# A GNN layer on one core: the head in eight pieces of x, with the batch-norm shift on GpSimd and x plus h by accumulating DMAs

**Trace summary.** The page is one execution under the profiler, slowest core; times in us unless marked ns, Lnnn a source line. Parts: engine busy times, 40 slices in busy tenths (PEclk is TensorE's granted clock), DMA queues, the critical chain, the costliest instruction groups (busy, mean ns, idle before and its releaser), DMA issues.

```text
span 1243.2 us, 20726 instructions
## 1 busy us (share of the span) xinstructions
PE 971.9 (78%) x6178; PEld 749.8 (60%) x6178; DVE 1091.8 (88%) x1488; ACT 630.8 (51%) x1405; POOL 875.1 (70%) x851
## 2 busy tenths in 40 slices
PE   0006788888888888888888888888888888888894
PEld 0005565766666665767666766657666677667572
DVE  7937799999999999999999999999999989999972
ACT  4502455454545555555545455555545465555543
POOL 6467777777777777777777777777777777777300
PEclk9998899899999999899999899999999989999996
DMA  8351445454444444444544444444544444444300
GB/s 250 152 161 52 136 126 143 120 156 123 141 130 132 136 125 138 122 141 124 151 127 133 125 135 136 124 138 125 154 117 145 134 127 136 125 136 124 100 21 7
DMA packets 173442, 159.53 MB, mean 128 GB/s; under 512 B 19811, under 2 KB 151411, under 8 KB 173411
## 3 DMA queue, kind: packets, MB, share of 16 engines
q1 hardware_dynamic: 146819, 104.66, 28.7%
q0 software_dynamic: 26592, 54.51, 15.7%
HBM read 148.81 MB, written 10.29 MB: 128 GB/s over the span
## 4 chain that ended last, share of the span: by engine, by line
DVE 59%; issue 15%; PE 13%; DVEq 5%; ACT 4%; POOL 3%; DMA 2%; ACTq 0%; SPq 0%; POOLq 0%
DVE zM L751 16%; DVE MM L759 16%; DVE S L780 9%; PE MT L952 5%; POOL S L491 3%; DVE oT L802 3%; PE MT L950 3%; DVE S L775 2%; PE DN L959 2%; PE DN L961 2%; DVEq L852 2%; DVEq L785 2%; DVE st L814 1%; DVE OH L742 1%; ACT MM L511 1%
## 5 line engine op out<-in xcount | busy, mean ns | idle before, releaser
L491 POOL DMA_INDIRECT S<-hn_rows,gidx x831 | 842.6, 1014 | 269.6 <-issue 252.3
L959 PE MATMUL DN<-OH,ex 128*128 128x128 f32 x1662 | 329.2, 280 | 13.7 <-DVE S L780 13.6
L961 PE MATMUL DN<-OH,S 128*128 128x128 f32 x1662 | 325.2, 278 | 0.0
L959 PEld LDWEIGHTS DN<-OH,ex 128*128 128x128 f32 x1662 | 256.8, 195 | 22.4 <-DVE S L780 22.4
L961 PEld LDWEIGHTS DN<-OH,S 128*128 128x128 f32 x1662 | 256.2, 195 | 0.0
L751 DVE TENSOR_TENSOR_SCAN zM<-cap,MM,zM 128x1920 f32<-128x1920 bf16 (+1 forms) x56 | 234.0, 4179 | 9.9 <-PE zM L939 6.1
L952 PE MATMUL MT<-MM,negI 128*128 128x512 f32 (+1 forms) x444 | 232.2, 606 | 0.0
L759 DVE TENSOR_TENSOR_SCAN MM<-cap,zM 128x1920 f32<-128x1920 bf16 (+1 forms) x56 | 230.2, 4110 | 0.0
L565 ACT ACTIVATE ex<-MT 128x512 f32<-128x512 f32 x222 | 120.0, 567 | 141.1 <-PE MT L952 141.1
L950 PEld LDWEIGHTS MT<-ident,MM 128*128 128x128 f32 x831 | 105.6, 149 | 132.9 <-issue 107.8
L939 PE MATMUL zM<-ident,MM 128*128 128x128 f32 x831 | 120.4, 290 | 61.3 <-ACT MM L554 60.6
(11 more groups left out here) (106 smaller groups left out, 869.9 us busy)
## 6 DMA issues: line engine op xcount, KB each, us to landing
S<-in_edge_attr SPq DMA_DIRECT2D x55, 960.0 KB
cap<-cap_row SPq DMA_DIRECT2D x56, 480.2 KB, 3.9
S<-hn_rows,gidx POOLq DMA_INDIRECT x831
xw<-xh_rows SPq DMA_DIRECT2D x56, 64.0 KB, 1.8
hw<-hn_rows SPq DMA_DIRECT2D x56, 64.0 KB
out_rows<-res SPq DMA_DIRECT2D x56, 64.0 KB
S<-in_x SPq DMA_DIRECT2D x4, 768.0 KB, 7.3
xh_rows<-S SPq DMA_DIRECT2D x4, 768.0 KB, 3.9
```

What stands on the lines that cost most here:

```text
L491: gp.indirect_dma_start(S[:, c.row, j, :], None, hn_dram[:, :], bass.IndirectOffsetOnAxis(ap=gidx[:, c.slot, j:j + 1], axis=0)).then_inc(s ...
L959: pe.matmul(DN[:, 0:P], ex[:, c.par, j, :], OH[:, c.par, j, :], start=(j == 0), stop=(j == c.tiles - 1), skip_group_check=True)
L961: ins = pe.matmul(DN[:, P:2 * P], S[:, c.msg, j, :], OH[:, c.par, j, :], start=False, stop=(j == c.tiles - 1), skip_group_check=True)
```

**Timings so far.**

- median of 3 runs: 1245.34 us (1243.49 to 1245.37)
- profiled execution: time 1245.0 us, span 1243.2 us, mean granted clock 0.958
- busy, share of the span: VectorE 88%, TensorE matmuls 78%, GpSimd 70%, weight loads 60%, ScalarE 51%
- DMA over the span: 159.53 MB, mean 128 GB/s
- first gather starts: 68.99 us after the span's start

**Reference program.**

```python
h = relu(layernorm(x))                        # (6250, 128), eps 1e-5
# the layer, with h as its input:
hn = relu((h - bn_mean) * rsqrt(bn_var + 1e-5) * bn_weight + bn_bias)
msg = relu(hn[src] + edge_attr) + 1e-7        # (106250, 128)
logits = msg * t
ex = exp(logits - segment_max(logits, dst)[dst])
denom = segment_sum(ex, dst)
agg = segment_sum(msg * ex / (denom[dst] + 1e-16), dst)
y = (agg + hn) @ W1 + b1
y = relu(layernorm(y) * ln_weight + ln_bias) @ W2 + b2
out = x + (h + y)
```

**Modification.** The head works in eight pieces of 6 tiles (the last has 7), loaded by the first DMAs of SyncE; they lie in pairs in slots 2 to 5 of S. h goes into the memory of the table of sums, and hn into MM, so that h times the batch-norm scale is written out of place. x + h is made by four accumulating DMAs from SBUF to SBUF, two pieces each, issued by GpSimd; GpSimd adds the batch-norm shift for every piece. The batch-norm rows are computed on one partition and broadcast by one matmul into PSUM, where VectorE reads the scale; ScalarE copies the shift to SBUF. A second copy of the reciprocal of the deviation is written to PSUM. The epsilons are the bias of ScalarE's square root (1e-5 for both). ScalarE clears the table, after its last use as h. The order of stores on SyncE is: hn pieces 0 and 1, x + h pieces 0 and 1, hn 2 and 3, x + h 2 and 3, hn 4 to 7, x + h 4 to 7.

```diff
@@ -27,6 +27,9 @@
 DEPTH = 2
 IOTA_BANK = 12
 LOOPS = (K - SLOTS) // SLOTS
+XQ = 8
+XJ = N // P // XQ
+X_SLOT = (3, 3, 4, 4, 5, 5, 2, 2)
 NB = 8
 RB = EP // P // NB
 NW = N + P
@@ -103,10 +106,12 @@
         oT = sb("oT", [P, 4, P])
         bnp = oT
         st = sb("st", [P, 6])
-        xst = sb("xst", [P, T, 6])
-        xmv = sb("xmv", [P, 4, T, 2])
-        xrs = sb("xrs", [P, 4, T])
-        xnm = sb("xnm", [P, 4, T])
+        zero_col = sb("zero_col", [P, 1])
+        eps_col = sb("eps_col", [P, 1])
+        xst = sb("xst", [P, 2, XJ + 1, 6])
+        xmv = sb("xmv", [P, XQ, XJ + 1, 2])
+        xrs = sb("xrs", [P, XQ, XJ + 1])
+        xnm = sb("xnm", [P, XQ, XJ + 1])
         mv = sb("mv", [P, 8])
         mvi = sb("mvi", [P, 2], I32)
         nr = sb("nr", [P, 4])
@@ -115,7 +120,6 @@
         yn = sb("yn", [P, H2])
         h2 = sb("h2", [P, 2, P])
         res = sb("res", [P, 2, H])
-        bnA, bnB = res[:, 0, :], res[:, 1, :]
 
         tile_dst = sb("tile_dst", [1, P], I32)
         tile_src = gidx[:, 0, 0:1]
@@ -130,19 +134,22 @@
         MT = [pb("MT0"), pb("MT1")]
         DN = pb("DN")
         PM = pb("PM")
+        bnA = MT[0][:, 0:H]
+        xrp = MT[1][:, 0:XQ * (XJ + 1)].rearrange("p (q j) -> p q j", q=XQ)
+        bnB = res[:, 1, :]
 
         s_turn_sp = sem("sync_waited")
         s_turn_gp = sem("gpsimd_waited")
         s_turn_dve = sem("vector_waited")
         s_idx = sem("idx_rows_loaded")
         s_bn = sem("bn_loaded")
-        s_x = [sem(f"x_piece_loaded{q}") for q in range(4)]
+        s_x = [sem(f"x_piece_loaded{q}") for q in range(XQ)]
         s_xvar = sem("x_variance_ready")
         s_xsd = sem("x_std_ready")
         s_xsc = sem("x_scale_ready")
         s_h = sem("h_piece_ready")
         s_xh = sem("x_plus_h_ready")
-        s_xhp = [sem(f"x_plus_h_stored{q}") for q in range(4)]
+        s_xhp = [sem(f"x_plus_h_stored{q}") for q in range(XQ)]
         s_par = sem("mlp_params_loaded")
         s_den = sem("denominator_ready")
         s_num = sem("numerator_ready")
@@ -156,8 +163,10 @@
         s_dve = sem("dve_steps")
         s_std = sem("bn_std_ready")
         s_hA = sem("h_times_A_ready")
-        s_aff0 = sem("hn_affine_done_first")
-        s_aff = sem("hn_affine_done")
+        s_bnr = sem("bn_rows_ready")
+        s_bnP = sem("bn_scale_broadcast")
+        s_shift = sem("bn_shift_copied")
+        s_aff = sem("hn_affine_summed")
         s_hn = sem("hn_piece_ready")
         s_hnp = sem("hn_stored")
         s_if = sem("idx_float_ready")
@@ -221,16 +230,17 @@
         s_out = sem("result_stored")
 
 
-        XQ, XJ = 4, N // P // 4
         XT = N - XQ * XJ * P
-        tiles = [XJ, XJ, XJ, XJ + 1]
-        XS = SLOTS - XQ
-        xq = [S[:, XS + q, 0:tiles[q], :] for q in range(XQ)]
-        hbuf = (MM[:, 0, :], MM[:, 1, :], MM[:, 2, :], MM[:, 3, :])
-        hq = [hbuf[q][:, 0:tiles[q] * H].rearrange("p (j c) -> p j c", c=H) for q in range(XQ)]
-
-        def bnB_rows(q):
-            return bnB.rearrange("p (a c) -> p a c", a=1).to_broadcast([P, tiles[q], H])
+        tiles = [XJ] * (XQ - 1) + [XJ + 1]
+        xq = [S[:, X_SLOT[q], XJ * (q % 2):XJ * (q % 2) + tiles[q], :] for q in range(XQ)]
+
+        def rows_of(t, q):
+            return t[:, q * XJ * H:(q * XJ + tiles[q]) * H].rearrange("p (j c) -> p j c", c=H)
+        hq = [rows_of(tab[:, :, :].rearrange("p a n -> p (a n)"), q) for q in range(XQ)]
+        gq = [rows_of(top, q) for q in range(XQ)]
+
+        def bn_rows(b, q):
+            return b.rearrange("p (a c) -> p a c", a=1).to_broadcast([P, tiles[q], H])
 
         def piece(rows, q):
             return rows[0:XQ * XJ * P, :].rearrange("(p q j) c -> q p j c", p=P, q=XQ)[q]
@@ -321,7 +331,11 @@
             def load_x(q):
                 sp.dma_start(xq[q][:, 0:XJ, :], piece(x, q)).then_inc(s_x[q], 16)
 
-            load_x(0)
+            for q in range(XQ):
+                load_x(q)
+
+            sp.dma_start(xq[XQ - 1][0:XT, XJ, :], x[N - XT:N, :]).then_inc(s_x[XQ - 1], 16)
+            sp.dma_start(xq[XQ - 1][XT:P, XJ, :], x[0:P - XT, :]).then_inc(s_x[XQ - 1], 16)
 
             FULL = (NB - 1) * RB * P
             last_rows = (E - FULL) // P
@@ -334,14 +348,6 @@
                 rest = E - FULL - last_rows * P - o
                 sp.dma_start(idx_i[last_rows:last_rows + 1, a, NB - 1, 0:rest],
                              arr[E - rest:E].rearrange("(a n) -> a n", a=1)).then_inc(s_idx, 16)
-            load_x(1)
-            for q, v in enumerate((bn_w, bn_b, bn_m, bn_v)):
-                sp.dma_start(bnp[:, q, :], v.rearrange("(a n) -> a n", a=1).to_broadcast([P, H])).then_inc(s_bn, 16)
-            load_x(2)
-            load_x(3)
-
-            sp.dma_start(xq[XQ - 1][0:XT, XJ, :], x[N - XT:N, :]).then_inc(s_x[XQ - 1], 16)
-            sp.dma_start(xq[XQ - 1][XT:P, XJ, :], x[0:P - XT, :]).then_inc(s_x[XQ - 1], 16)
             with nc.allow_non_contiguous_dma(reason="small parameter columns"):
                 sp.dma_start(tcol[:, :], t_in.rearrange("(a n) -> a n", a=1).to_broadcast([P, 1])).then_inc(s_par, 16)
                 sp.dma_start(lncol[:, 0, :], ln_w.rearrange("(h c) -> c h", c=H)).then_inc(s_par, 16)
@@ -369,33 +375,37 @@
                 sp.dma_start(cap[:, b, :], cap_dram[bass.ds(c.k * CE, CE + 1)].rearrange("(a n) -> a n", a=1)
                              .to_broadcast([P, CE + 1])).then_inc(s_capr[b], 16)
 
-            for u in range(XS):
+            for u in range(RING - 1):
                 load_edges(Chunk(0, u))
 
             def store_xh(q):
-                sp.wait_ge(s_xh, q + 1)
+                sp.wait_ge(s_xh, 16 * (q // 2 + 1))
                 sp.dma_start(piece(xh_dram, q), xq[q][:, 0:XJ, :]).then_inc(s_xhp[q], 16)
 
             def store_hn(q):
                 sp.wait_ge(s_hn, q + 1)
-                sp.dma_start(piece(hn_dram, q), hq[q][:, 0:XJ, :]).then_inc(s_hnp, 16)
-
-            for q in range(XQ - 1):
+                sp.dma_start(piece(hn_dram, q), gq[q][:, 0:XJ, :]).then_inc(s_hnp, 16)
+
+            for a in range(2):
+                store_hn(2 * a)
+                store_hn(2 * a + 1)
+                store_xh(2 * a)
+                store_xh(2 * a + 1)
+            for q in range(4, XQ):
+                store_hn(q)
+            sp.dma_start(hn_dram[N - XT:N, :], gq[XQ - 1][0:XT, XJ, :]).then_inc(s_hnp, 16)
+            for q in range(4, XQ):
                 store_xh(q)
-            for q in range(XQ - 1):
-                store_hn(q)
-            store_xh(XQ - 1)
             sp.dma_start(xh_dram[N - XT:N, :], xq[XQ - 1][0:XT, XJ, :]).then_inc(s_xhp[XQ - 1], 16)
-            store_hn(XQ - 1)
-            sp.dma_start(hn_dram[N - XT:N, :], hq[XQ - 1][0:XT, XJ, :]).then_inc(s_hnp, 16)
             sp.wait_ge(s_capc, 1)
             for b in range(NB):
                 sp.dma_start(cap_dram[1 + b * RB * P:1 + (b + 1) * RB * P].rearrange("(r p) -> r p", p=P),
                              capw[:, b, :]).then_inc(s_capw, 16)
             sp.dma_start(cap_dram[0:1].rearrange("(a n) -> a n", a=1), cap0w[:, :]).then_inc(s_capw, 16)
 
-            sp.wait_ge(s_xhp[0], 16)
-            load_edges(Chunk(0, XS))
+            sp.wait_ge(s_xhp[XQ - 2], 16)
+            sp.wait_ge(s_xhp[XQ - 1], 32)
+            load_edges(Chunk(0, RING - 1))
             sp.wait_ge(s_capw, 16 * (NB + 1))
             load_cap(Chunk(0, 0))
             sp.wait_ge(s_hnp, 16 * (XQ + 1))
@@ -469,13 +479,23 @@
             gp.memset(ones_row[:, :], 1.0)
             gp.memset(ones_col[:, :], 1.0)
             gp.memset(c15[:, :], 1.5).then_inc(s_const, 1)
-            gp.memset(tab[:, :, :], 0.0).then_inc(s_tab0, 1)
+            gp.memset(eps_col[:, :], LNEPS)
+            gp.memset(zero_col[:, :], 0.0).then_inc(s_const, 1)
+
+            def x_plus_h(a):
+                gp.wait_ge(s_h, 2 * a + 2)
+                wait_count(gp, s_xh, 16 * a)
+                n = tiles[2 * a] + tiles[2 * a + 1]
+                lo = 2 * a * XJ * H
+                gp.dma_start(S[:, X_SLOT[2 * a], 0:n, :].rearrange(tiles_flat),
+                             tab[:, :, :].rearrange("p a n -> p (a n)")[:, lo:lo + n * H], accum_op=ALU.add).then_inc(s_xh, 16)
+
+            gp.wait_ge(s_shift, 1)
             for q in range(XQ):
-                if q == XQ - 1:
-                    gp.wait_ge(s_hA, 1)
-                    gp.tensor_tensor(hq[0], hq[0], bnB_rows(0), ALU.add).then_inc(s_aff0, 1)
-                gp.wait_ge(s_h, q + 1)
-                gp.tensor_tensor(xq[q], xq[q], hq[q], ALU.add).then_inc(s_xh, 1)
+                gp.wait_ge(s_hA, q + 1)
+                gp.tensor_tensor(gq[q], gq[q], bn_rows(bnB, q), ALU.add).then_inc(s_aff, 1)
+                if q % 2:
+                    x_plus_h(q // 2)
             gp.wait_ge(s_hnp, 16 * (XQ + 1))
 
             def turn(c):
@@ -483,7 +503,8 @@
                     return
                 gp.wait_ge(s_gi, c.k + 1)
                 if c.peeled and c.k < RING:
```

(114 more changed lines are left out.)

**Outcome.** The kernel now needs 1.7% more time.

| | before | changed |
|---|---|---|
| median | 1244.41 us (4 runs, 1242.79 to 1245.37) | 1265.2 us (4 runs, 1263.94 to 1266.15) |
| ratio to before | | 1.0168 (95% interval 1.015 to 1.0185) |
| span of the profiled execution | 1243.2 us | 1262.1 us |
| first gather starts | 68.99 us | 55.99 us |
| first and last forward scan start | 97.2 and 1203.2 us | 86.9 and 1222.1 us |

A forecast was written before the change was run, and what follows sets the result against it. The head was taken as bound by preparing hn: ScalarE's stream and last store to 46 us, transfers 45 to 55 us, so first gather at 48 us, 21 us earlier, nearly all reaching the end: 1224 us, range 1214 to 1234.

The forecast's parts named there:

- What the head saves should reach the end nearly whole.: Main part: VectorE is busy 92% of the time there, so the head's saving of 21 us should nearly all reach the end.
- The first gather at 48 us: End of the head: the first gather starts at 48 us, 21 us before the 68.99 us of the kernel before.
- ScalarE's stream: Head: tiles 19.7 us, ReLUs 6.2, roots and copies about 2.5; starts about 9.5, ends 41 with waits; last store lands at 46.
- the transfers: Head: 13.6 MB of loads, stores and accumulations at 245 GB/s, with a share of 0.81 busy, take 45 to 55 us.
- The way to a slower end that was named: Accumulating DMAs at a third of the rate hold up SyncE's stores; first gather 75 us, total 1251 us; slower 0.05.
- the hold-up of VectorE by GpSimd: Head, ahead of hn: a VectorE scalar_tensor_tensor on 12 values a partition takes 3.13 us while GpSimd adds x and h.
- Clearing the table on ScalarE: Moved from GpSimd: takes 12 us by ScalarE's ReLU rate, ending near 60 us, before the first chunk is gathered.

**Why the prediction was wrong.**

It forecast 1224 us (1214 to 1234), 21 us faster, with a chance of 0.92 for faster; the kernel takes 1265.2 us against 1244.4 us before, 21 us slower.

**The main cause: VectorE's loop no longer stays resident in its instruction buffer.** The change makes VectorE's program ahead of that loop longer, from 384 to 403 instructions; the loop itself is the same 304. From then on the trace of the changed kernel shows five packets of instructions fetched in each pass of the loop (20 from 600 to 1,100 us, none before), and the first scan of a pass waits 3.9 to 4.2 us for nothing that the profile shows, where it waited 0.4 to 0.5. Seven kernels give the case for it. "Added" are inert instructions in VectorE's program ahead of the loop, and in "before, 24 added" and "before, 84 added" nothing else differs from the kernel before:

| kernel | instructions ahead of the loop | remainder by 128 | fetches, 600 to 1,100 us | wait ahead of the scans, us | time, us |
|---|---|---|---|---|---|
| before | 384 | 0 | 0 | 3.3 | 1244.4 |
| changed | 403 | 19 | 20 | 28.6 | 1265.2 |
| before, 24 added | 408 | 24 | 20 | 24.4 | 1270.7 |
| changed, 60 added | 463 | 79 | 0 | 3.2 | 1228.2 |
| changed, 60 added, a semaphore for each accumulating transfer | 463 | 79 | 0 | 3.2 | 1232.5 |
| before, 84 added | 468 | 84 | 0 | 3.2 | 1246.3 (one execution) |
| changed, 128 added | 531 | 19 | 20 | 28.8 | 1266.4 (one execution) |

With 60 inert instructions added, the changed kernel falls from 1265.2 to 1228.2 us. So the place of the code costs 37 us, and the rest of the change is worth 15.9 us (1228.2 against 1244.1 for the kernel before, measured beside it; ratio 0.9875, interval 0.9854 to 0.9896). The profiled executions add up in the same way: the first forward scan starts 10.3 us earlier (86.9 against 97.2), the stretch from the first to the last scan is 6.7 us shorter once the code lies well (1099.3 against 1106.0) and 35.9 us longer again where it lies badly (1135.2): -10.3 - 6.7 + 35.9 = +18.9 us, which is the difference of the spans, 1262.1 less 1243.2.

Of the 36 us, 25 are the wait ahead of the first scan of each pass; some 8 more are in three other waits of VectorE in the main part, each of which is 2 to 5 us longer in sum.

The Trainium skill, "Runtime: NRT & Kernel Launch", section "Instruction fetch mechanics", says that a taken branch whose target lies outside the window of two pages that the engine holds must wait for the page to be fetched. With that rule the trace agrees: the wait stands behind the branch back, 4.1 us long, and two of a pass's five packets are moved inside it. The page gives 16 KiB for a block (256 instructions). Here the packets have 8,192 bytes, half of that, and the measurement decides: with 128 instructions more the changed kernel is slow again. A loop of 304 instructions covers at least three packets of 128, and yet in its good places nothing is fetched from 600 to 1,100 us, so the engine held more than two of them. Which blocks the five packets are, and where the good places begin and end, no run shows.

**"What the head saves should reach the end nearly whole."** This step of the forecast failed: it took the main part to stay as it was, and put the fetching of VectorE's code at nothing. That term was 37 us, more than all that the head saved. With the code well placed the step comes out: the first gather starts 13.4 us earlier (55.57 against 68.99 us), and the kernel is 15.9 us faster. The 2.5 us more were in no term of the forecast. In the traces the two kernels part ahead of the third chunk, where VectorE waits 4.9 us for gathered rows in the kernel before and not in the changed one with 60 added; why wasn't tried. Nothing in the forecast counted the instructions ahead of the loop or looked at the instruction queue, which in the trace of the kernel before holds 19 packets in all and none between 600 and 1,100 us.

**The first gather at 48 us.** It came at 55.99 us, so this term, 21 us, was 13. Of the two bounds that the forecast worked out, ScalarE's stream (41 us, and a store) and the transfers (45 to 55 us), the second was the one that held, at its upper end:
- ScalarE's stream was sized about right where it was free: 0.40 us a tile, 0.83 us a ReLU. It then stood still for two stretches of over 4 us, since GpSimd, which makes the shift that ScalarE waits for, was itself waiting for the accumulating transfers (13.4 us in sum). Freed from that, with a semaphore for each of these transfers, ScalarE's last ReLU of hn ended at 39.9 us.
- The bytes were nearly right, 13.6 MB forecast and 14.8 MB moved by 56 us; the rate was not. The accumulating transfers take 39.0% of the 16 DMA engines for 2.36 MB from 20 to 50 us, which is 202 GB/s by their own time; the ordinary queue moves 5.95 MB in 60.0%, 331 GB/s. The forecast put both at one rate, 245 GB/s at a share of 0.81, which is 302 GB/s with the engines full; measured were 277 GB/s from 20 to 50 us. The last store of hn was issued at 48.3 us and took 6.7 us. Freeing GpSimd from the wait brought its issue to 42.0 us, but it then took 13.9 us: the first gather stayed at 57 us. The DMA engines, with a busy share of 0.97 to 1.02 from 20 to 50 us, are the limit of the new head.

The queue rows of the changed kernel for 20 to 50 us (packets, MB, share of 16 engines) that these rates come from:

```profile
q1 hardware_dynamic: 5277, 5.95, 60.0%
q0 software_dynamic: 432, 2.36, 39.0%
```

**The way to a slower end that was named** (accumulating transfers at a third of the rate, first gather at 75 us, 1251 us) isn't what happened. They ran at some six tenths of the ordinary rate, and the first gather still came 13 us earlier than before.

**Held:** the hold-up of VectorE by GpSimd went away from the head's chain (0.16 us for the small instruction that took 3.13 us). In the changed kernel none of these eight instructions meets a GpSimd addition. With a semaphore for each accumulating transfer one of them does, and with its operand in PSUM it still takes 0.16 us; that the operand does it is argued from this row, as no run moved it alone. Off the chain the hold-up stayed: two VectorE instructions of the index work, begun during GpSimd's last additions, took 2.18 and 3.09 us, and 0.69 and 1.22 us in the kernel before, where no addition ran beside them. Clearing the table on ScalarE took 10.8 us of the 12 forecast; it ended at 71.9 us, later than the 60 forecast, since the last accumulating transfer landed late, but ahead of the first addition of gathered rows at 78.8 us.

**What to carry to other kernels.**

Before a change ahead of a hardware loop is priced, count how many instructions it adds to each engine's program ahead of the loop, and look at the page's instruction queue in a stretch of steady passes: none there means that the loop is resident, packets in every pass (five here) that it isn't. If an edit far from the loop makes each pass slower by the same few microseconds, with a wait for nothing shown at the branch back, add inert instructions ahead of the loop (60 here), in a wait that is there anyway, before the edit is judged. And a DMA that accumulates should be priced by bytes at its own, lower rate wherever the DMA engines are already full.

**What the runs showed of the hardware.**

- A loop of 304 VectorE instructions stayed resident with 384, 463 and 468 instructions ahead of it (remainders 0, 79 and 84 by 128) and did not with 403, 408 and 531 (19, 24, 19). The edges of the good range weren't measured. A bad place costs five packets of 8,192 bytes and 3.8 to 5.3 us a pass in this kernel (26.6 to 37.0 us over seven branches back).
- 84 inert VectorE instructions in the wait for the first gather cost nothing that can be told from noise (1246.25 us in one execution; 1243.08 to 1246.65 us without them).
- An accumulating transfer of 768 KB from SBUF to SBUF took 8.2 to 11.1 us to land while other transfers ran, and moved 202 GB/s by its own DMA time, against 331 GB/s for the ordinary ones beside it (estimates from bytes and shares of the 16 engines, 20 to 50 us).
- Beside a running GpSimd addition, VectorE's instructions with one operand in PSUM kept their time (0.16 us for 7 elements a partition, 0.95 us for 768), and batch-norm statistics of 6 tiles, read from SBUF, kept 1.25 us (at 22.39 us in the changed kernel). A tensor_tensor with both operands in SBUF took 2.98 and 3.09 us in place of 1.23 and 1.22, a tensor_scalar 2.18 us in place of 0.69; in the kernel before, the small instruction, with both operands in SBUF, took 3.13 us for 12 elements.
